# Loads of x in four quarters of a block, spread over the steps of the block before their use

## The diff under test

One load of four 256 KB transfers becomes four groups of four 64 KB transfers, each group four steps of the block. For block n+4 the groups wait for the beginning of steps 0, 3, 6 and 12 of window n. Blocks 0 to 3 are loaded as before. The reader of a block waits for all of its quarters, on semaphores of their own.

```diff
+        def wait_loaded(eng, m):
+            if m < 4:
+                eng.wait_ge(x_loaded[m % NX], (m // NX + 1) * NJ * DMA)
+            else:
+                eng.wait_ge(x_quarter[m % NX], ((m - 4) // NX + 1) * NQ * NJ * DMA)
...
+            def load_quarter(m, q, n, t):
+                if not live(m):
+                    return
+                sp.wait_ge(h_turned, STEPS * n + t + 1)
+                if q == 0:
+                    after(sp, x_turned, NQ * (m - NX + 1))
+                start = STEPS * m + QT * q
+                for j in range(NJ):
+                    sp.dma_start(x_in[G * j:G * j + G, m % NX, QT * q:QT * q + QT],
+                                 x_rows[j][:, start:start + QT, :]).then_inc(x_quarter[m % NX], DMA)
...
             for n in range(NB):
-                load(n + 4)
+                load_quarter(n + 4, 0, n, 0)
+                load_quarter(n + 4, 1, n, 3)
+                load_quarter(n + 4, 2, n, 6)
                 store(n - 1, NQ - 1)
-                for q in range(NQ - 1):
-                    store(n, q)
+                store(n, 0)
+                store(n, 1)
+                load_quarter(n + 4, 3, n, 12)
+                store(n, 2)
...
             def max_step(m, t):
                 if t == 0:
-                    dve.wait_ge(x_loaded[m % NX], (m // NX + 1) * NJ * DMA)
+                    wait_loaded(dve, m)
```

More of the change, by code:

```diff
@@ L151, in build @@
         x_loaded = [sem(f"x_loaded{i}") for i in range(NX)]
+        x_quarter = [sem(f"x_quarter{i}") for i in range(NX)]
         x_turned = sem("x_turned")
```

## What the kernel has to compute

```
x: (32, 512, 512) f32     # batch, sequence, features
ys = cond / sqrt(512);  d = rsqrt((ys*ys) @ (w0*w0) + 1e-8)
x1 = x + ((x * ys[:, None, :]) @ w0) * d[:, None, :]
xw = x1 @ Wx + b
h  = cond;  for each of 512 steps t:  h = tanh(xw[:, t] + h @ Wh);  hs[:, t] = h
out = x1 + hs
```

## Baseline

| What | Value |
|---|---|
| median of 3 runs | 1201.75 us (1199.83 to 1203.44) |
| the profiled execution's own time | 1206.61 us |
| span of its profile | 1204.6 us |
| PE busy | 1150.0 us, 95% |
| VectorE, GpSimd, ScalarE busy | 62%, 64%, 39% |
| chain that ended last | PE 90%, VectorE 3%, issue 3%, GpSimd 2% |
| DMA queue 1 (loads and stores) | 69.32 MB, 27.2% of 16 engines |
| DMA queue 8, kind "instruction" | 226 packets, 3.70 MB, 1.4% |
| load of x: four of 256 KB, median from issue to landing | 5.9 us |
| store of a quarter: four of 64 KB, median from issue to landing | 1.8 us |

### One profiled run, no edit

One profiled execution on the slowest core, in us unless ns is written; L12 is line 12 of the kernel. 1 busy time (PEld: TensorE's weight loads), 2 busy tenths in 40 slices (PEclk: granted clock), 3 DMA queues, 4 the chain that ended last, 5 costly groups with the idle time before them and its releaser, 6 DMA issues.

```text
span 1204.6 us, 63652 instructions
## 1 busy us (share of the span) xinstructions
PE 1150.0 (95%) x28896; PEld 806.0 (67%) x28896; DVE 748.9 (62%) x2315; ACT 470.1 (39%) x1037; POOL 770.1 (64%) x636
## 2 busy tenths in 40 slices
PE   4889999999999998999999999999999999999986
PEld 1356777776776666777666666677667777676664
DVE  5556666666666665666666666666666666565443
ACT  1353444444344442434444344444434344434421
POOL 0576676776676665676777667677766767666721
PEclk9999999999999999999999999999999999999999
DMA  9502332233233312233223223322222331211111
GB/s 195 88 20 54 66 73 64 48 64 66 58 70 73 73 34 56 60 73 73 57 48 71 58 62 73 73 63 49 65 61 58 73 71 42 63 27 25 38 38 46
DMA packets 143511, 74.44 MB, mean 62 GB/s; under 512 B 10500, under 2 KB 141704, under 8 KB 143240
## 3 DMA queue, kind: packets, MB, share of 16 engines
q1 hardware_dynamic: 142664, 69.32, 27.2%
q10 hardware_dynamic: 576, 1.05, 0.4%
HBM read 36.77 MB, written 33.55 MB: 58 GB/s over the span
## 4 chain that ended last, share of the span: by engine, by line
PE 90%; DVE 3%; issue 3%; POOL 2%; ACT 1%; DMA 1%; SPq 0%; POOLq 0%; DVEq 0%
PE z L723 37%; PE xw_ps L649 27%; PE y_ps L649 26%; DMA x_in<-in_x_dram 1%; POOL xs L344 0%; POOL x_t L333 0%; POOL wx_lo L327 0%; DVE x_t L402 0%; DVE xmax L416 0%; ACT h_r L263 0%; DVE z L502 0%; DVE h_t L509 0%; ACT x_hi L277 0%; POOL o_t L354 0%; DVE xs L562 0%
## 5 line engine op out<-in xcount | busy, mean ns | idle before, releaser
L723 PE MATMUL z<-wh_sb,h_t 128*32 128x128 f32 x16384 | 554.6, 273 | 27.2 <-issue 15.4
L723 PEld LDWEIGHTS z<-wh_sb,h_t 128*32 128x32 f32 x16384 | 429.6, 110 | 172.9 <-DVE h_t L509 152.7
L263 ACT ACTIVATE h_r<-z 128x128 f32<-128x128 f32 x512 | 141.6, 276 | 652.0 <-DVE z L502 651.9
L502 DVE TENSOR_TENSOR z<-z,xwb 128x128 f32<-128x128 f32 x512 | 153.4, 300 | 329.6 <-PE z L723 329.6
L337 POOL TENSOR_TENSOR x_lo<-x_s,x_hi 128x512 f16<-128x512 f32 x124 | 144.2, 1163 | 188.3 <-ACT x_s L279 188.3
L354 POOL TENSOR_TENSOR o_t<-h_t,x_t 128x512 f32<-128x512 f32 x128 | 163.7, 1279 | 121.6 <-DVE h_t L509 96.0
L649 PE MATMUL y_ps<-xs_hi,w_hi 128*32 128x512 f16 x2176 | 223.1, 381 | 0.3 <-issue 0.3
L509 DVE STREAM_TRANSPOSE h_t<-h_r 128x128 f32<-128x128 f32 x512 | 159.6, 312 | 96.1 <-ACT h_r L263 96.1
L649 PE MATMUL y_ps<-xs_lo,w_hi 128*32 128x512 f16 x1984 | 209.9, 381 | 0.1
L649 PE MATMUL y_ps<-xs_hi,w_lo 128*32 128x512 f16 x1984 | 209.7, 380 | 0.1
L649 PE MATMUL xw_ps<-x_lo,wx_hi 128*32 128x512 f16 x1984 | 204.6, 379 | 0.0
(11 more groups left out here) (78 smaller groups left out, 843.3 us busy)
## 6 DMA issues: line engine op xcount, KB each, us to landing
x_in<-in_x_dram SPq DMA_DIRECT2D x128, 256.0 KB, 5.9
out_dram<-o_r SPq DMA_DIRECT2D x512, 64.0 KB, 1.8
w_sb<-in_L_cond_weight_dram ACTq DMA_DIRECT2D x4, 256.0 KB, 4.6
wx_sb<-in_L_cond_Wx_dram SPq DMA_DIRECT2D x4, 256.0 KB, 8.8
wh_sb<-in_L_cond_Wh_dram SPq DMA_DIRECT2D x4, 256.0 KB, 8.4
cond_r<-in_cond_dram SPq DMA_DIRECT2D x4, 16.0 KB, 3.9
bias_r<-in_L_cond_b_dram SPq DMA_DIRECT2D x1, 2.0 KB
```

Of the source, the lines that this page charges most:

```text
L263: nc.scalar.activation(h_r[:, t % 2], z[t % 2][:, 0:128], ACT.Tanh).then_inc(h_done, 1)
L502: nc.vector.tensor_tensor(z[t % 2][:, 0:128], z[t % 2][:, 0:128], xwb[:, n % 2, t], ALU.add).then_inc(z_summed, 1)
L723: mm = nc.tensor.matmul(z[t % 2][G * j:G * j + G, 0:128], h_t[:, (t - 1) % STEPS, k], wh_sb[:, k, 128 * j:128 * j + 128], start=(k == 0), ...
```

## Measured

Change in run time: -1.6%.

The changed kernel takes 1183.2 us (median, 1182.61 to 1184.04) beside 1200.79 us for the kernel before on the same chip (1199.13 to 1203.44). The ratio is 0.9835, 95% interval 0.9808 to 0.9862: faster by 17.6 us. The profiled execution took 1184.04 us, its span is 1182.0 us; the one of before, at 1206.61 us, was on the long side of its runs, so the two spans differ by 22.6 us, more than the medians do.

A forecast was written before the change was run, and what follows sets the result against it. The prediction took TensorE, busy for 95% of the span, to bound the kernel. Of 16 us at stake (26 windows at 0.63 us) it counted on 12, forecasting 1190 us, range 1182 to 1200.

The forecast's parts named there:

- the holes in TensorE's stream: Stops of TensorE, three of 2.47, 4.12 and 2.27 us, 7 to 8 us after a 1 MB load, taken for late instructions.
- The sum: 26 windows with loads at 35.53 us each against 34.90 undisturbed: 16 us at stake, 12 of them counted on.
- The way to slower: Last quarter lands 10 us after its step begins; VectorE and recurrence wait 1.3 us in 28 blocks: about 1238 us; chance 0.05.

## Review

### Why the prediction came out as it did: the mechanism right, the gain too small

The main cause of the 17.6 us: a load of 1 MB, queued in 2 us, kept TensorE's instruction packets waiting, TensorE ran out of instructions, and the change lets no such amount pile up. In the trace of before two instruction packets lay up to 11.4 us apart where 4.8 us is usual, and TensorE stood still for 15.4 us in ten waits of the recurrent matmuls that name no releaser. All of them begin whole packets of 256 instructions apart in TensorE's stream, so each time at a packet's end. After the change the longest distance is 7.1 us and no such wait is left.

**What bounds the kernel, and where the change acts.** The prediction took the holes in TensorE's stream, 7 to 8 us after a load's issue, for late instructions, not for late data. This was right. With 1 MB of extra loading beside the changed kernel, read by nobody, the time rose from 1183.2 to 1196.52 us. With the old whole load moved from the end of a window to step 6 it was 1196.06 us, so the place alone was not the cause; with the quarters issued one after another at the old place it was 1184.79 us. With the old transfers of 256 KB sent one at a time it was 1183.85 us, so the size of a transfer was not the cause either.

**The sum.** The prediction put 16 us at stake, 0.63 us in each of 26 windows (a window is the work on one block of 16 steps), and counted on 12 of them, because there would be four times as many bursts: 1190 us, range 1182 to 1200. That step failed: none of the loss stayed. In the changed kernel all 30 windows after the first take 34.9 us. A queue of 256 KB delays an instruction packet too little to matter: with halves, 512 KB at once, the time was still 1185.15 us without holes. So bursts four times as many cost nothing where each stays below what the stream bears.

The 16 us were also short. The sum went from one load's issue to another's and ended with the last at 1021.81 us, so it left out the hole at 1029.99 us, which the prediction itself had named: that window took 38.9 us in place of 34.9. Counted from the start of one window to the next, the 26 windows before it lost 17.3 us and this one 4.0 us: 21.3 us in the execution whose trace was read. That one took 1206.61 us beside a median of 1200.79 us, and in the median one about 17.6 us were to be had. That 16 us lies near 17.6 is partly luck: a long execution made up for what the sum left out. The measured 1183.2 us is at the low edge of the range; the ratio of 0.9835 applied to the 1201.75 us given before makes 1181.9 us, just outside.

**The way to slower.** The prediction feared that the last quarter, issued four steps before its use, would come late. It doesn't. One last quarter was issued from 505.50 to 508.74 us; such transfers land in a median of 2.3 us, so by about 511 us; the next window begins at 513.97 us. From 100 to 1160 us VectorE waits for no load.

**The role of the phase.** What a load costs depends on when the next instruction packet falls due. In the trace of before the loads issued at 667.86 and 702.79 us saw a packet begin 0.9 us after them and their windows lost nothing; the load at 451.93 us saw the next one only 8.5 us later, and the window took 40.7 us. Packets and windows drift against each other: the 908 matmuls and 904 weight loads of an undisturbed window make 7.08 packets (an estimate, at 64 bytes each), so after about 13 windows the packets fall due at the same places again. The largest losses do come in runs of windows, one from 415 us and one from 878 us, 13 windows later. This fits that the runs of before scatter from 1195.3 to 1206.7 us (19 runs) where the changed kernel stays within 1.5 us (4 runs). I take the 4.7 us that the load moved to step 6 gained for this luck: most of its holes fell into other windows (537 to 752 us). That was read from traces and not tested by a run of its own, so a small share for the place stays open.

**Where the instructions waited.** Queue 8 moved 226 packets of 16 KiB, and 15.4 us of TensorE's waits for them were not hidden. The Trainium skill, "Runtime: NRT & Kernel Launch", section "Instruction fetch mechanics", says that instructions come in blocks of 16 KiB through a DMA queue of the sequencer's own, and that this is mostly hidden; this trace agrees on the blocks, but those 15.4 us weren't hidden. The latest of the late packets began 8.5 us after the load's issue. "DMA: Bandwidth & Descriptors" of the Trainium skill, section "Queues, rings and completion order", says that each DMA engine takes its queues in turn, packet by packet. By that rule alone an instruction block would not wait out a whole load, and here it came that late; whether it waited in the DMA engines or ahead of them, no run here shows.

### What to carry to other kernels

Where a busy TensorE stops in the middle of a product and the profile names no releaser, compare the time with the issue of the last large load, and look whether the instruction queue moved a packet meanwhile. Count also whether the stops lie whole packets of instructions apart. If no packet moved, cut what is queued at once, by smaller loads or by spacing them, even if the data isn't needed any earlier or later; in this kernel 512 KB at a time was harmless and 1 MB was not. When summing such a loss, compare every window with an undisturbed one, to the end of the last hole and not to the last load.

### What the runs showed of the hardware

In this kernel TensorE's instructions reach only a short way ahead: the holes at 421.77, 459.15 and 1029.99 us began 10.1 us after the packet of instructions ahead of the late one had begun. That is about two of the usual distances of 4.8 us. All 33 holes of the three kernels that have them (before the change, the whole load at step 6, 1 MB extra) begin whole packets of 256 instructions apart and end 2.5 to 3.0 us after a packet has begun.

A hole can cost more than its length. In the 2.8 us after the hole of 4.12 us the granted clock was 0.50, that is 1.2 GHz in place of 2.4, after the engine had stood idle; a group of four matmuls that took 0.43 us before took 0.70 us, and the next step took 1.4 us longer than the median one. After the hole of 2.27 us at 1029.99 us it fell to 0.50 as well, and a step took 1.7 us longer; after the one of 2.47 us at 421.77 us it stayed at 1.00. The stages of the kernel before, around these holes (length, busy times, PE clock, DMA share, GB/s):

```profile
424.30:427.00 2.70, 2.70 (x66) 1.91 (x70) 1.58 (x6) 1.49 (x3) 0.41 (x1) 1.00 0.02 6
...
450.00:459.10 9.10, 9.10 (x245) 6.95 (x237) 5.84 (x20) 2.44 (x6) 4.01 (x4) 1.00 0.66 131
459.10:463.20 4.10, 0.05 (x2) 0.00 (x0) 0.00 (x0) 0.00 (x0) 0.98 (x1) 1.00 0.20 34
463.20:466.00 2.80, 2.73 (x32) 1.70 (x35) 1.43 (x5) 1.50 (x3) 0.12 (x1) 0.50 0.02 6
...
1034.00:1036.00 2.00, 2.00 (x32) 1.48 (x28) 0.77 (x3) 0.00 (x0) 1.21 (x1) 0.50 0.00 0
```
